# Sorted experts with six gathers in flight and a shared one-hot chain, and wider streams on TensorE

## What was changed

Six gathers are in flight instead of four. The gates' chain moves from GpSimd to VectorE, behind the indices; the last four of ten lane one-hots are made by ScalarE; the logits are computed ahead of the rows' transposes. Some products on TensorE get their columns doubled (a later product overwrites the second half, or nothing reads it), and some whose result nothing reads are added. Two semaphores are merged or dropped.

```diff
+EARLY = 6
-SORTS = 4
+SORTS = 6
         def gathered(pe, x, n, bank):
             for q in range(4):
                 at = q * n % Q
-                last = pe.matmul(B[:, bank + q * n // Q, at:at + n], L["back"][:, q, :], x, start=True, stop=True)
+                wide, xs = (n, x) if 4 * n > Q else (2 * n, twice(x))
+                last = pe.matmul(B[:, bank + q * n // Q, at:at + wide], L["back"][:, q, :], xs, start=True, stop=True)
...
-            pool.tensor_tensor(gd[:, :], lm[:, :], lm[:, :], ALU.subtract).then_inc(sem("moe_gate"), 1)
...
-            act.wait_ge(sem("moe_gate"), 1)
+            act.wait_ge(sem("moe_route"), 4)
             act.activation(ge[:, :], gd[:, :], ACT.Exp).then_inc(sem("moe_gexp"), 1)
+            act.wait_ge(sem("moe_route"), 18)
+            for t in range(EARLY, NR):
+                last = act.activation(offs[:, t - EARLY, :], lane, ACT.Abs, scale=-1.0, bias=mlane[:, t:t + 1])
+            last.then_inc(sem("moe_lanes"), 1)
+            act.wait_ge(sem("moe_lanes"), 1)
+            act.activation(lanes[:, EARLY:, :], offs[:, :, :], ACT.Relu, scale=-1.0, bias=1.0).then_inc(sem("moe_lanes"), 1)
...
+            def idle_stream(bank, n):
+                for k in range(n):
+                    pe.matmul(B[:, bank, 0:CHUNK], L["w3"][:, :], L["pat"][:, 0, 0:CHUNK], start=True, stop=True)
+            for c in range(4):
                 if c >= 2:
                     pe.wait_ge(sem("tok_h"), c)
+                idle_stream(4 + c % 2, (1, 6, 6, 4)[c])
+                pe.wait_ge(sem("tok_prod"), c + 1)
                 pe.matmul(B[:, 4 + c % 2, 0:CHUNK], L["w3"][:, :], prod[:, c, :], start=True, stop=True) \
...
-                    last = pe.matmul(B[0:SEQ, k + 2, m * SEQ:(m + 1) * SEQ], kg[:, c % 2, m * SEQ:(m + 1) * SEQ],
-                                     qg[:, c % 2, m * SEQ:(m + 1) * SEQ], start=True, stop=True)
+                    last = pe.matmul(B[0:SEQ, k + 2, m * SEQ:(m + 2) * SEQ], kg[:, c % 2, m * SEQ:(m + 1) * SEQ],
+                                     twice(qg[:, c % 2, m * SEQ:(m + 1) * SEQ]), start=True, stop=True)
...
-                        last = pe.matmul(B[:, k + (1, 3)[blk], m * SEQ:(m + 1) * SEQ],
-                                         vtok[:, u, m, blk * P:(blk + 1) * P], kern[:, u, m, :], start=True, stop=True)
+                        last = pe.matmul(B[:, k + (1, 3)[blk], m * SEQ:(m + 2) * SEQ],
+                                         vtok[:, u, m, blk * P:(blk + 1) * P], twice(kern[:, u, m, :]),
+                                         start=True, stop=True)
...
+            pe.wait_ge(sem("rows_out"), 5)
+            for k in range(8):
+                pe.matmul(B[:, 0, :], L["identb"][:, :], L["identb"][:, :].unsqueeze(1).to_broadcast([P, 4, P]),
+                          start=True, stop=True)
+            pe.wait_ge(sem("moe_route"), 37)
             for t in range(NR):
                 for v in range(PARTS):
...
-            dve.wait_ge(sem("moe_gexp"), 1)
-            dve.reciprocal(gr[:, :], ge[:, :]).then_inc(sem("moe_gexp"), 1)
-            dve.wait_ge(sem("moe_route"), 15)
             dve.tensor_scalar(mjobx[:, :], mslot[:, :], -(JOB - 1) / 2, 1.0 / JOB, ALU.add, ALU.mult) \
...
-            for t in range(NR):
+            for t in range(EARLY):
                 dve.tensor_scalar(lanes[:, t, :], lane, mlane[:, t:t + 1], None, ALU.is_equal).then_inc(sem("moe_route"), 1)
...
             dve.tensor_tensor(jfrom[:, :], B[0:JOB, 7, 0:JOBS], jlow[:, :], ALU.add).then_inc(sem("moe_route"), 1)
+            dve.wait_ge(sem("moe_gexp"), 1)
+            dve.reciprocal(gr[:, :], ge[:, :]).then_inc(sem("moe_gexp"), 1)
...
+            dve.tensor_tensor(gg[:, :], ge[:, :], gr[:, :], ALU.mult).then_inc(sem("moe_route"), 1)
...
+            dve.tensor_copy(gparts[:, 0], gg[:, :]).then_inc(sem("moe_route"), 1)
+            dve.tensor_copy(jexpert[:, :], jcount[:, :]).then_inc(sem("moe_route"), 1)
...
+            dve.tensor_tensor(picks[:, :, 3:6, :], picks[:, :, 2, :].unsqueeze(2).to_broadcast(gates),
+                              gparts[:, :, :].rearrange("p v n -> p n v").unsqueeze(3).to_broadcast(gates), ALU.mult) \
+               .then_inc(sem("moe_route"), 1)
```

More of the change, by code:

```diff
@@ L205, in build @@
             .bitcast(BF16).rearrange("p (n v j) -> p n v j", n=NR, v=6)
+        at = EXPERTS * 4 * P + NR * JOB // 2 + NR * 6 * JOBS // 2
+        offs = arena3[0:ROUTE, at:at + (NR - EARLY) * JOB // 2].bitcast(BF16).rearrange("p (n l) -> p n l", n=NR - EARLY)
         rows = view(arena4, 0, JOBS, 2 * P)
@@ L374, in spread, with twice @@
             return last
+        def twice(x):
+            p, n = x.shape
+            return x.unsqueeze(1).to_broadcast([p, 2, n])
         def gathered(pe, x, n, bank):
@@ L580, in _ @@
                     head_keys(p * 2 + u, u)
-            loaded(pool, "sortb")
-            pool.wait_ge(sem("moe_route"), 2)
-            pool.tensor_tensor(gd[:, :], lm[:, :], lm[:, :], ALU.subtract).then_inc(sem("moe_gate"), 1)
[L586 to L603, removed]
             def gather(j):
@@ L617, in _ @@
             pool.wait_ge(sem("rows_stored"), 48)
-            pool.wait_ge(sem("moe_route"), 32)
+            pool.wait_ge(sem("moe_route"), 28)
             for j in range(SORTS):
                 gather(j)
-            pool.wait_ge(sem("moe_route"), 36)
+            pool.wait_ge(sem("moe_route"), 40)
             for j in range(JOBS):
@@ L974, in _ @@
                       start=True, stop=True)
-            pe.wait_ge(sem("key_unit"), 2)
+            pe.wait_ge(sem("key_steps"), 6)
             pe.transpose(B[:, 7, 0:KEYS], kk[:, :, :, :].rearrange("p a b c -> p (a b c)"), L["ident"][0:KEYS, 0:KEYS]) \
               .then_inc(sem("key_turned"), 1)
+            def idle_stream(bank, n):
+                for k in range(n):
+                    pe.matmul(B[:, bank, 0:CHUNK], L["w3"][:, :], L["pat"][:, 0, 0:CHUNK], start=True, stop=True)
             for c in range(4):
-                pe.wait_ge(sem("tok_prod"), c + 1)
                 if c >= 2:
                     pe.wait_ge(sem("tok_h"), c)
+                idle_stream(4 + c % 2, (1, 6, 6, 4)[c])
+                pe.wait_ge(sem("tok_prod"), c + 1)
                 pe.matmul(B[:, 4 + c % 2, 0:CHUNK], L["w3"][:, :], prod[:, c, :], start=True, stop=True) \
@@ L1146, in pk_scatter @@
                 n = width(i)
-                pe.wait_ge(sem("pk_bt"), i + 1)
                 pe.wait_ge(sem("pk_bt_act"), i + 1)
@@ L1353, in token_rows @@
                 return pe.transpose(B[0:ROUTE, bank, at:at + P], x[:, t * ROUTE:(t + 1) * ROUTE], L["ident"][:, :])
+            loaded(pe, "wr")
             pe.wait_ge(sem("ln_out"), 4 * LN_MOE + 4)
+            for t in range(NR):
+                pe.wait_ge(sem("ln_done"), 4 * LN_MOE + ((t + 1) * ROUTE - 1) // Q + 1)
+                last = pe.matmul(B[0:ROUTE, 4, t * EXPERTS:(t + 1) * EXPERTS], x2[:, t * ROUTE:(t + 1) * ROUTE],
+                                 L["wr"][:, :], start=True, stop=True)
+            last.then_inc(sem("moe_sums"), 1)
             for t in range(8):
@@ L1358, in _ @@
             last.then_inc(sem("rows_turned"), 1)
-            loaded(pe, "wr")
-            pe.wait_ge(sem("ln_done"), 4 * LN_MOE + 4)
-            for t in range(NR):
-                last = pe.matmul(B[0:ROUTE, 4, t * EXPERTS:(t + 1) * EXPERTS], x2[:, t * ROUTE:(t + 1) * ROUTE],
-                                 L["wr"][:, :], start=True, stop=True)
-            last.then_inc(sem("moe_sums"), 1)
             for t in range(4):
@@ L1367, in _ @@
             last.then_inc(sem("rows_turned"), 1)
-            pe.wait_ge(sem("moe_route"), 6)
+            pe.wait_ge(sem("moe_route"), 7)
             for t in range(NR):
@@ L1388, in _ @@
             for t in range(NR):
-                pe.wait_ge(sem("moe_route"), 21 + t)
+                pe.wait_ge(*((sem("moe_route"), 21 + t) if t < EARLY else (sem("moe_lanes"), 2)))
                 last = pe.matmul(B[0:JOB, 7, 0:3 * JOBS], lanes[:, t, :], picks[:, t, 0:3, :].rearrange("p v j -> p (v j)"),
@@ L1392, in _ @@
             last.then_inc(sem("moe_sums"), 1)
-            pe.wait_ge(sem("moe_gate"), 8)
+            pe.wait_ge(sem("rows_out"), 5)
[3 more added lines that the diff above has]
+            pe.wait_ge(sem("moe_route"), 37)
             for t in range(NR):
@@ L1418, in job_down @@
                 elif j == 1:
-                    pe.wait_ge(sem("moe_route"), 36)
+                    pe.wait_ge(sem("moe_route"), 40)
                 for k in range(4):
@@ L1474, in _ @@
                 dve.tensor_tensor(kk[:, d], L["keys"][:, :, :], kr[:, :].unsqueeze(2).to_broadcast([KEYS, 2, 32]),
-                                  ALU.mult).then_inc(sem("key_unit"), 1)
+                                  ALU.mult).then_inc(sem("key_steps"), 1)
             dve.wait_ge(sem("tok_weight_steps"), 2)
@@ L1662, in onehots @@
                 for b in range(ACT_B, EB):
[L1663 to L1666, removed]
```

(73 more changed lines are left out.)

## The computation

```python
h = tok(inputs)                                   # g * tanh(softplus(g)) * inner, then W3
h = concat([cls, h])
h = h + gau(layernorm(h))                         # square(relu(q k + w)) v, gated by u, then o_w
h = h + product_key_lookup(layernorm(h))
h = h + block(layernorm(h))
x = layernorm(h)
logits = x @ Wr + br
top, idx = top_k(logits, 1)
gate = softmax(top, axis=1)                       # of one value
for e in range(8):
    oe = relu(x @ W1[e] + b1[e]) @ W2[e] + b2[e]
    out += where(idx == e, gate * oe, 0)
h = h + out
```

## Where the time went without the edit

| | us |
|---|---|
| median of 3 runs | 588.97 (584.49 to 589.88) |
| profiled execution, its own time | 592.25 |
| its span | 590.0 |
| busy: TensorE / VectorE / ScalarE / GpSimd | 401.7 / 382.1 / 271.9 / 119.4 |
| from 500 us to the end: TensorE / VectorE / GpSimd busy of 90 us | 46.8 / 28.2 / 38.1 |
| starts of gathers on the chain of waits | 508.92, 520.95, 530.78, 540.55, 551.23, 560.97, 571.48 |
| share of gathers' landing in that chain, 440 to 590 us | 15.9% |

### One profiled run, no edit

How to read it: one execution, slowest core, us unless ns; L and a number is a source line. 1 busy time by engine, 2 the same in 40 slices (tenths; PEclk the granted TensorE clock), 3 DMA queues, 4 the chain that set the end, 5 groups by cost and what they waited for, 6 DMA issues and landing times.

```text
span 590.0 us, 9895 instructions
## 1 busy us (share of the span) xinstructions
PE 401.7 (68%) x2871; PEld 348.1 (59%) x2871; DVE 382.1 (65%) x2207; ACT 271.9 (46%) x668; POOL 119.4 (20%) x154
## 2 busy tenths in 40 slices
PE   3579998994206584848475354999998897464635
PEld 3467786894206373737455354977886776354635
DVE  4963355649999999999999945155774154432322
ACT  3143325747265847374666558005553443132312
POOL 0100000010103140403121221016530000435352
PEclk9879779958555856666575657579997988588888
DMA  8600000000000000000000000300000001202010
GB/s 264 239 2 2 0 1 1 1 1 2 1 1 2 1 2 1 0 0 0 0 0 1 1 1 1 142 1 1 0 0 1 1 2 31 78 21 53 23 39 10
DMA packets 8028, 13.65 MB, mean 23 GB/s; under 512 B 2798, under 2 KB 5802, under 8 KB 7609
## 3 DMA queue, kind: packets, MB, share of 16 engines
q1 hardware_dynamic: 6713, 10.58, 5.5%
q0 software_dynamic: 1280, 2.64, 1.8%
HBM read 11.61 MB, written 2.11 MB: 23 GB/s over the span
## 4 chain that ended last, share of the span: by engine, by line
DVE 40%; PE 40%; ACT 7%; issue 5%; DMA 4%; POOL 1%; POOLq 0%; DVEq 0%; SPq 0%; ACTq 0%
PE PS L380 6%; DVE arena L1623 4%; DVE pk_iu L1637 4%; DMA arena<-scratch_dram,jfrom 4%; DVE pk_iu L1622 4%; DVE pk_raw L1630 3%; DVE arena L1663 3%; PE PS L1274 3%; DVE pk_raw L1614 2%; PE PS L1410 2%; PE PS L1153 2%; PE PS L1260 2%; PE PS L389 2%; PE PS L1422 2%; ACT arena L777 2%
## 5 line engine op out<-in xcount | busy, mean ns | idle before, releaser
L1153 PE MATMUL PS<-arena 128*128 128x48 bf16 x520 | 54.1, 284 | 66.3 <-ACT arena L781 66.3
L1153 PEld LDWEIGHTS PS<-arena 128*128 128x128 bf16 x520 | 52.6, 150 | 69.5 <-issue 69.5
L1167 PE MATMUL PS<-wg,in_up 128*128 128x128 f32 (+1 forms) x192 | 46.4, 413 | 9.8 <-POOL wg L524 9.8
L1167 PEld LDWEIGHTS PS<-wg,in_up 128*128 128x128 f32 x192 | 40.5, 239 | 16.2 <-POOL wg L524 13.3
L777 ACT ACTIVATE arena<-eb,in_cols 128x256 bf16<-128x256 bf16 (+1 forms) x112 | 45.9, 497 | 2.4 <-DVE eb L1655 2.4
L380 PE MATMUL PS<-inv,in_back 128*128 128x65 f32 (+1 forms) x288 | 39.0, 294 | 7.1 <-DVE inv L432 3.7
L380 PEld LDWEIGHTS PS<-inv,in_back 128*128 128x128 f32 x288 | 36.4, 206 | 9.6 <-DVE inv L432 4.7
L781 ACT ACTIVATE arena<-arena 128x256 bf16<-128x256 bf16 (+1 forms) x112 | 35.5, 404 | 0.3
L1993 DVE TENSOR_TENSOR arena<-PS,arena 128x128 f32<-128x128 f32 x16 | 4.7, 292 | 47.0 <-PE PS L1422 46.9
L1105 PE MATMUL PS<-kbd,qt 128*128 128x256 f32 x64 | 28.3, 619 | 9.9 <-ACT qt L684 9.9
L524 POOL TENSOR_TENSOR wg<-wc,gelu 32x384 f32<-32x384 f32 (+1 forms) x28 | 26.8, 957 | 21.0 <-ACT wc L792 19.8
(11 more groups left out here) (289 smaller groups left out, 1038.5 us busy)
## 6 DMA issues: line engine op xcount, KB each, us to landing
in_mw<-in_mw_dram SPq DMA_DIRECT2D x1, 2576.0 KB
arena<-in_mw_dram SPq DMA_DIRECT2D x1, 2048.0 KB, 7.6
arena<-in_pat_dram SPq DMA_DIRECT2D x1, 1024.0 KB, 5.9
scratch_dram<-arena SPq DMA_DIRECT2D x2, 416.0 KB
arena<-in_tokw_dram SPq DMA_DIRECT2D x1, 512.0 KB, 3.9
in_w<-in_w_dram SPq DMA_DIRECT2D x2, 256.0 KB, 4.4
in_uvw<-in_uvw_dram SPq DMA_DIRECT2D x1, 320.0 KB
in_qkv<-in_qkv_dram SPq DMA_DIRECT2D x1, 320.0 KB, 3.8
```

The lines of the kernel that those rows point to most:

```text
L1153: last = pe.matmul(B[:, 4 + g // (n // 4), at:at + 48], bt(n)[:, k, :, :, g].rearrange("p j b -> p (j b)"), aw(n)[:, :, :, k, :].rearrange ...
L1167: last = pe.matmul(B[:, bank, 0:QUAD * n], L["up"][:, a, :], wg[:, :, 0:n, a, q], start=(a == 0 and q == 0), stop=(a == EA - 1 and q == PA ...
```

## Forecast, written ahead of the run

The prediction took the job loop's gather waits, and a stage ahead of it, as the bound on the chain of waits: 589 - 24 (loop) - 3.5 (routing) - 3 (streams) = 558.5, forecast 559 us, range 549 to 572.

## Timing with the edit

Change in run time: -6.8%.

The changed kernel takes 547.05 us (median of four executions, 546.81 to 572.97) against 587.87 us before: a ratio of 0.9318, 95% interval 0.9267 to 0.9369, 41 us less. The forecast was 559 us, range 549 to 572. One of the four executions, the one profiled, took 572.97 us with TensorE at its lower clock through the attention, whose loop the change does not touch (0.50 of the upper clock over 400 to 450 us, 0.90 in the second profile), so the rows of after come from a second profile of the same kernel, such executions count in the medians and spreads given here but not in the ratios, and where another kernel was profiled in one, only stages ahead of the attention or behind it are read.

The account below looks back on a forecast made before the run.

Parts of the forecast that it names:

- the routing: Between logits and first gather: VectorE's 2.98 us wait moves behind the indices, logits start earlier, ScalarE makes four one-hots; about 3.5 us.
- The loop's mechanism: Job loop at the end: hops of about 10 us advance two jobs; six gathers in flight advance four, 2.5 us a job.
- 15 x 2.77 = 41.6 us, 24 us less: Job loop: GpSimd's 2.77 us per gather and scatter becomes the limit for 15 jobs, against 65.4 us before.
- I count 3 net: Gated unit and products around it: doubled streams at TensorE's speed hide up to 7 us, 3 net of wider broadcasts.
- as neutral: Streams of added products ahead of the third tokenizer product: taken to neither gain nor cost time.
- the 7 us that the prediction saw hidden: Gated unit: two pairs of slow projection (3.57 us for 8 instructions) and the products around them hide up to 7 us.
- The way to end slower: About 596 us if gathers and scatters share one queue, hops grow to 15 us, streams and gates cost 7; chance 0.02.

## Afterwards

### Why the prediction was right in direction and too cautious

The main cause of the 41 us is the depth of the gathers. With six in flight and nothing else changed, the kernel took 557.62 us, 0.947 of the time before, and its loop over the jobs (first sum to the end of the last) 36.8 us instead of 66.6. The prediction added up 24 us for the loop, 3.5 for the routing and 3 for the wider and added products on TensorE, 30.5 in all; the loop and those products gave about 6 us more each.

- **The loop's mechanism was right.** The prediction said that a job's scatter stands ahead of the gather four jobs later while its result already waits for the gather two jobs later, so that one hop of about 10 us, the gather's landing in it, advances two jobs; with six in flight it would advance four, and GpSimd's issue would be the limit. After the change the chain runs mostly along GpSimd's scatters and gathers, one gather each 2.77 us ((528.03 - 503.10) / 9): the distance predicted.
- **The loop's size was wrong: the step "15 x 2.77 = 41.6 us, 24 us less".** A pair of scatter and gather is not paid for each of 15 jobs. Six gathers are started ahead, ten stand in the loop, nine distances apart. The sum is 3.1 us from the first result to the first of these gathers, 9 x 2.77 = 24.9 us, and 8.8 us from the last gather to the last result: 36.8. With eight in flight it is 3.1 + 7 x 2.81 + 9.0 = 31.8 us, which is what that kernel measured. The end row was misread as well: 583.30 us was the fifteenth job's sum, not the sixteenth's, which came 0.9 us later. Together the term came to 29.8 us, 6 more than forecast. The sixteenth sum in the timeline of the kernel before:

```profile
584.19 0.29 DVE L1993 TENSOR_TENSOR arena<-PS,arena 128x128 f32<-128x128 f32 x1 [0.21 <-PE PS L1422]
```

- **The streams, columns doubled and unread products added to raise TensorE's clock, were mis-sized: the step "I count 3 net", and "as neutral" for the unread products ahead of the third tokenizer product.** Without any of them the changed kernel took 556.19 us, about 9 us more (4 to 13 by the intervals). In the kernel before, TensorE's granted clock fell to 0.57 of its upper level over 55 to 65 us although the engine was busy for 9.72 of these 10 us, mostly with the gated unit's products of 65 columns, and the product of kernel and values (32 instructions) and the projection (8) took 6.16 and 3.57 us. With doubled columns the clock stays at 1.00 and the first takes 3.85 us; the second takes 1.92 us, of which 4 instructions, 0.89 us, are left on the chain. The whole unit went from 42.9 to 36.0 us. With the columns narrow and the unread products kept it stayed at 43.0 us and the kernel at 558.22; with the unread products gone and the columns doubled it took 36.0. The unread products only bring the tokenizer's end and the first norm forward by 2.6 us. Of the 7 us that the prediction saw hidden it counted less than half; the unit gave back nearly all. The wider products cost little: a broadcast of 32 instructions takes 3.84 us on the chain where it took 3.79, and the score products 0.91 where they took 0.48. These wider score products also leave TensorE idle for 0.77 us instead of 1.19 ahead of the product of kernel and values, and no run separates this shorter pause from the wider columns. The Trainium skill, "TensorE: Matmul & The Clock Gate", section "Part 1: The HAM clock gate (the "warmup" mystery)", says that the throttled state is the default and that activity releases it. The trace agrees in so far as the clock over 20 to 33 us is 1.00 with the unread products and 0.72 before; it shows too that the clock fell in a stretch where the profile has the engine busy almost throughout. The chain of waits of the kernel before:

```profile
53.15 0.48 PE PS L1019 x8
...
55.28 6.16 PE PS L1029 x32
...
86.17 3.79 PE PS L380 x32
```

- **The routing was right in part of its step and wrong in its worth.** The prediction took 3.5 us off the way from the logits to the first gather: VectorE's wait for ScalarE's exponential moves behind the indices, the logits start earlier, and ScalarE makes four of the ten one-hots. The indices are indeed ready 8.4 us after the logits' sum instead of 11.6. But ScalarE still does the exponential ahead of its one-hots, so the indices wait for ScalarE by another way (VectorE idle for 1.73 us below). And the first gather now stands for the rows it reads: the chain passes 4.56 us of the store's landing, which comes 0.8 us behind the indices. The first gather starts 1.9 us behind the indices instead of 1.1, and the first job's sum comes another 0.8 us later behind that gather. So 1.7 us were left behind the logits' sum. Ahead of it the rows' transposes, 0.87 us on the chain before, have left the chain: 2.6 us of 3.5 in the traces, and none that the times show. The timeline of the changed kernel:

```profile
482.94 1.28 ACT L918 ACT_TABLE_LOAD   x1
...
486.33 0.21 PEld L1393 LDWEIGHTS PS<-arena 104*128 104x128 bf16 x4 [1.19 <-ACT arena L925]
...
486.71 0.17 DVE L1964 COPY jlow<-PS 128x16 f32<-128x16 f32 x1 [1.73 <-PE PS L1393]
```

The chain of waits of the kernel before:

```profile
491.92 0.87 PE PS L1353 x8
492.79 1.77 PE PS L1362 x20
```

- **The way to end slower did not come.** The prediction saw the kernel at 596 us if gathers and scatters share a queue that lengthens each hop to 15 us and the added work costs 7 us. On the chain landings took 3.5 to 3.7 us with six in flight (3.6 to 4.0 with the depth alone changed), where they took 2.9 to 4.2 before.

Left open: 4.3 us between the query projection and the attention's end, and, of the 2.3 us behind it up to the logits, what the transposes do not explain. The kernel without streams shows shortenings of 3.0 and 2.9 us there, the one with narrow columns 0 and 0.5, so these runs do not show which part of the change accounts for them.

### What to carry to other kernels

In a ring of transfers, count how many items one turn of the wait advances, then count the issues that really stand inside the loop: those started ahead are free, and the last landing and the last item are paid once. Where TensorE's products are short and its clock falls although it looks busy, try more columns of the product already there before adding unread work: here they cost little and the clock stayed at 1.00 in most profiles, while after unread work ahead of the stage alone it fell again inside the stage (1.00 over 20 to 33 us, 0.54 over 55 to 65). When a wait leaves a chain, look at the next arrival at the same place; here it was a store's landing, 0.8 us behind.

### What the runs showed of the hardware that had not been expected

- Doubling 65 columns to 130 in 32 products moved a whole broadcast from 3.79 to 3.84 us at the same clock (1.00). The weight loads beside them took 3.65 us in both, which suggests that the loads set the pace.
- The doubled columns did not hold the clock in every execution: with eight gathers in flight the second pass of the gated unit took 4.83 us for the 32 instructions that took 3.85 in the first pass, and 3.47 us for 8 of the projection of which 4 took 0.89 on the chain of the first.
- In the denser job loop TensorE's clock was higher without any added product, 1.00 instead of 0.85, and its busy time in the same 245 products fell from 38.2 to 29.6 us with the depth alone changed.
